# One block for all stages, two down products moved behind the attention's first products, and one residual moved ahead of a normalisation

**Trace summary.** One profiled execution on the slowest core, in us unless ns is written; L12 is line 12 of the kernel. 1 busy time (PEld: TensorE's weight loads), 2 busy tenths in 40 slices (PEclk: granted clock), 3 DMA queues, 4 the chain that ended last, 5 costly groups with the idle time before them and its releaser, 6 DMA issues. The chain is left out here.

```text
span 660.2 us, 11305 instructions
## 1 busy us (share of the span) xinstructions
PE 649.0 (98%) x4061; PEld 561.4 (85%) x4061; DVE 452.5 (69%) x1263; ACT 242.7 (37%) x519; POOL 119.9 (18%) x197
## 2 busy tenths in 40 slices
PE   9999999999999998999999999999999999999998
PEld 5787888978888897999998998878888978889788
DVE  6977586667746557876867867857676765866553
ACT  5423232332333324444445434343233232323321
POOL 1203041241104203321221302101011010110100
PEclk9999999999999999999999999999999999999999
DMA  7470020000000000000000000000100000000001
GB/s 249 154 229 1 1 80 17 1 0 0 0 0 1 1 0 1 1 1 1 1 2 0 3 0 1 1 1 1 33 1 32 7 25 32 0 32 0 32 1 65
DMA packets 17019, 16.72 MB, mean 25 GB/s; under 512 B 1744, under 2 KB 16464, under 8 KB 16976
## 3 DMA queue, kind: packets, MB, share of 16 engines
q1 hardware_dynamic: 15600, 14.33, 6.8%
q10 hardware_dynamic: 1376, 1.84, 0.8%
HBM read 11.96 MB, written 4.19 MB: 24 GB/s over the span
## 5 line engine op out<-in xcount | busy, mean ns | idle before, releaser
L304 PE MATMUL s<-xt_hi,gu_hi 128*128 128x512 f32 x384 | 124.1, 404 | 0.0
L304 PE MATMUL s<-xt_lo,gu_hi 128*128 128x512 f32 x384 | 121.0, 395 | 0.1
L304 PE MATMUL s<-xt_hi,gu_lo 128*128 128x512 f32 x384 | 120.6, 395 | 0.0
L584 DVE TENSOR_TENSOR moe_gu<-moe_sg,s 128x512 f32<-128x512 f32 x96 | 65.7, 684 | 77.6 <-PE s L304 46.8
L498 ACT ACTIVATE moe_h_hi<-moe_hid 128x512 fp32r<-128x512 f32 x96 | 60.7, 632 | 155.2 <-DVE moe_hid L590 154.4
L733 PE MATMUL q<-dn_hi,moe_h_hi 128*128 128x256 f32 x384 | 110.0, 286 | 1.7 <-DVE x L600 0.9
L733 PE MATMUL q<-dn_hi,moe_h_lo 128*128 128x256 f32 x384 | 107.9, 281 | 0.0
L733 PE MATMUL q<-dn_lo,moe_h_hi 128*128 128x256 f32 x384 | 107.7, 281 | 0.0
L304 PEld LDWEIGHTS s<-xt_lo,gu_hi 128*128 128x128 f32 x384 | 72.0, 188 | 17.8 <-DVE xt_lo L237 0.4
L304 PEld LDWEIGHTS s<-xt_hi,gu_lo 128*128 128x128 f32 x384 | 72.0, 187 | 17.6
L304 PEld LDWEIGHTS s<-xt_hi,gu_hi 128*128 128x128 f32 x384 | 68.3, 188 | 15.3 <-issue 0.5
(11 more groups left out here) (203 smaller groups left out, 1058.4 us busy)
## 6 DMA issues: line engine op xcount, KB each, us to landing
x<-in_x SPq DMA_DIRECT2D x7, 512.0 KB, 3.6
out<-x SPq DMA_DIRECT2D x7, 512.0 KB, 2.9
moe_raw_gu<-in_wq SPq DMA_DIRECT2D x3, 512.0 KB, 8.3
moe_raw_gu<-in_proj SPq DMA_DIRECT2D x3, 512.0 KB, 6.0
wq_proj<-in_w_down SPq DMA_DIRECT2D x1, 768.0 KB, 9.9
moe_raw_gu<-in_w_gate ACTq DMA_DIRECT2D x1, 640.0 KB, 5.9
moe_raw_gu<-in_w_up ACTq DMA_DIRECT2D x1, 640.0 KB, 7.9
wk<-in_wk SPq DMA_DIRECT2D x1, 512.0 KB, 3.9
```

What stands on the lines that cost most here:

```text
L304: last = self.nc.tensor.matmul(out, self.w[a][:, k, block_of], b[:, par, k, :], start=i == 0, stop=i == len(terms) - 1)
L584: nc.vector.tensor_tensor(gu[:, fb % 2, :], sg[:, fb % 2, :], up_ps[fb % 2], ALU.mult).then_inc(gu_done, 1)
```

**Starting point.**

| what | value |
| --- | --- |
| time, median of 3 runs | 662.31 us (661.89 to 662.41) |
| profiled execution, its own time | 662.04 us |
| span of the profile | 660.2 us |
| granted TensorE clock | 1.0 |
| TensorE (PE) busy | 649.0 us, 98% |
| weight loads (PEld) busy | 561.4 us, 85% |
| VectorE (DVE) busy | 452.5 us, 69% |
| ScalarE (ACT) busy | 242.7 us, 37% |
| GpSimd (POOL) busy | 119.9 us, 18% |

**Reference program.**

```python
x = x + 0.5 * moe(layernorm(x))        # 8 experts, top 2, softmax over the two scores
x = x + attention(layernorm(x))        # causal, 16 heads summed into one score
x = x + 0.5 * moe(layernorm(x))        # the same weights again

def moe(x):                            # x: 4 x 1024 x 256
    weights = softmax of the top two router scores, zero for the other experts
    hidden = silu(gate(x)) * up(x)     # 8 experts x 96 features
    return down(hidden, weights)

def attention(x):
    Q, K, V = x @ WQ.T + bQ, x @ WK.T + bK, x @ WV.T + bV     # K, V repeated for the heads
    scores = Q K^T over all heads at once, causal
    return softmax(scores) / sqrt(128) @ V @ proj
```

**Patch.** All three stages are written into one block, which is opened ahead of the first. The first mixture leaves its last two down products and their residuals to the attention, which issues the downs behind the products v(0) and y(0), and the residuals behind the VectorE work on them. The second statistics of the attention move ahead of the first normalisation (and their GpSimd part ahead of the low part of the first value). In the second chunk of the first mixture (`late`) the residual of the first tile stands ahead of the normalisation. The buffers of the attention are allocated in another order.

```diff
-def moe_phase(nc, name, x, consts, w, banks, prep, warm, load=None, store=None, fold=None, after=None):
+def moe_phase(nc, block, name, x, consts, w, banks, prep, warm, load=None, store=None, fold=None, after=None):
...
-        block = ctx.enter_context(nc.Block())
+        tail = {}
...
                 if late:
+                    residual(c - 1, 0)
                     prep.normalise(dve, c + 1)
...
                 for k in range(CT):
-                    if not first and not (put_off and last and k >= CT - KD):
+                    if not first and not (put_off and last and k >= CT - KD) and not (late and k == 0):
                         residual(c - 1, k)
...
-            for k in range(CT):
-                if fold is not None and k < len(halves):
+            for k in range(len(halves) if fold is not None else CT):
+                if fold is not None:
...
                 residual(CHUNKS - 1, k)
+            tail["residual"] = residual
...
-            for t in range(CT):
+            for t in range(len(halves) if fold is not None else CT):
                 down(CHUNKS - 1, 1, t)
+            tail["down"] = down
+        return tail
...
-def attention_phase(nc, x, consts, fold, banks, warm, first, prep):
+def attention_phase(nc, block, x, consts, fold, banks, warm, first, prep, rest):
...
-        block = ctx.enter_context(nc.Block())
...
             rstd_of(CT)
+            rstd_of(CT + 1)
             v_low(0)
-            rstd_of(CT + 1)
...
             statistics(CT)
+            statistics(CT + 1)
             normalise(CT)
-            statistics(CT + 1)
             v_value(0)
             y_low(0)
+            for t in range(CT - KD, CT):
+                rest["residual"](CHUNKS - 1, t)
...
             v(0)
             y(0)
+            for t in range(CT - KD, CT):
+                rest["down"](CHUNKS - 1, 1, t)
...
+        block = ctx.enter_context(nc.Block())
+        rest = moe_phase(nc, block, "moe1", x, consts, w, banks, moe1_prep, warm, load=load, fold=fold, after=first)
+        attention_phase(nc, block, x, consts, fold, banks, warm, first, moe2_prep, rest)
```

More of the change, by code:

```diff
@@ L1005, in sem @@
             return ctx.enter_context(nc.semaphore(f"att_{n}"))
+        assert RING == 3
+        xn, v_f = sb("xn", [P, 2, D]), sb("v_f", [P, 2, VW])
+        yt_hi, yt_lo = sb("yt_hi", [P, 2, KD, 2 * P], F32R), sb("yt_lo", [P, 2, KD, 2 * P], F32R)
         stats, mv = sb("stats", [P, RS, 6]), sb("mv", [P, RS, 2])
         veps, rstd = sb("veps", [P, RS]), sb("rstd", [P, RS])
-        xn = sb("xn", [P, 2, D])
-        assert RING == 3
+        neg_max, bias = sb("neg_max", [P, 2]), sb("bias", [P, 2])
+        total, inv = sb("total", [P, 2]), sb("inv", [P, 2])
+        v_hi = sb("v_hi", [P, VR, D], F32R)
+        prob = sb("prob", [P, 2, T])
+        pt_hi, pt_lo = sb("pt_hi", [P, QT, P], F32R), sb("pt_lo", [P, QT, P], F32R)
+        v_lo = sb("v_lo", [P, VR, D], F32R)
         xt_hi, xt_lo = ([prep.buf[n][:, 1, :, :], sb(n, [P, KD, CN], F32R)[:, :, :], prep.buf[n][:, 0, :, :]]
                         for n in ("xt_hi", "xt_lo"))
[L1013 to L1019, removed]
         s_ps, pt_ps = banks["s"], banks["q"][0:2]
@@ L1465, in build @@
                                        for n, arrivals in (("prep1", (sem("x_in"), tile_in)), ("first", ()), ("prep2", ())))
-        moe_phase(nc, "moe1", x, consts, w, banks, moe1_prep, warm, load=load, fold=fold, after=first)
-        attention_phase(nc, x, consts, fold, banks, warm, first, moe2_prep)
+        block = ctx.enter_context(nc.Block())
+        rest = moe_phase(nc, block, "moe1", x, consts, w, banks, moe1_prep, warm, load=load, fold=fold, after=first)
+        attention_phase(nc, block, x, consts, fold, banks, warm, first, moe2_prep, rest)
         out_t = out.rearrange("b (n p) d -> p (b n) d", p=P)
-        moe_phase(nc, "moe2", x, consts, w, banks, moe2_prep, warm, store={"out": out_t, "sem": sem("stored")})
+        moe_phase(nc, block, "moe2", x, consts, w, banks, moe2_prep, warm, store={"out": out_t, "sem": sem("stored")})
 def kernel(**inputs):
```

**Forecast.** TensorE was taken to bound the kernel, busy 649.0 of 660.2 us. 662.31 - 1.6 (block changes) - 1.4 (first value and y waits) - 0.75 (chunk-two residual) = 658.55 us; with refills 658.7, range 658.0 to 660.0.

**Outcome.** The kernel now needs 0.59% less time.

The change takes 658.38 us (median of 4 runs, 657.83 to 659.10) against 662.36 us before (4 runs, 661.89 to 662.78): ratio 0.9941, 95% interval 0.9923 to 0.9958. It is faster by 3.98 us.

What follows compares the result with a forecast made beforehand.

Steps and rivals of the forecast that it cites:

- The second change of block: Between the attention and the second mixture: TensorE's idle after a sequencer's block change goes with one block, 0.8 us.
- the residual: Chunk two, first mixture: fits almost wholly into VectorE's idle gap ahead of the normalisation, third down starts earlier, minus 0.75 us.
- the waits at the attention's start: TensorE's idle for the block change (0.8 us), first value (0.5) and low part of first y (0.9) should vanish.
- a term of 0.15 us for slower first matmuls: Whole kernel: a few first matmuls still pay a refill, which moves the sum from 658.55 to 658.7 us.
- The strongest way to the other side: Block changes cost as much inside one block, residuals stall the attention's start by two downs: 664.4 us; slower given 0.03.
- The changes of block: Either side of the attention: one block takes away both of TensorE's idle stretches of 0.8 us, minus 1.6 us.

**Why the prediction was right.**

**The main cause.** Most of the gain is idle time of TensorE at the attention's start. From the last transposes of the first mixture to the first scores the kernel took 15.37 us and now takes 12.38, with TensorE listed as busy in all 12.38 of them (13.17 of 15.37 before): 3.0 us of the 4.6 us gained between the first down of chunk two and the end. With only the two deferred downs and their residuals put back ahead of the attention's products the stretch took 14.46 us and the kernel 660.19 us, so the deferral alone carries 2.1 us. It works because the chain statistics, reciprocal root on GpSimd, normalisation, value, low part of y, on VectorE in the main, no longer begins behind the last residual: it begins at 241.66 us, under the attention's first products, and has 4.27 us of down products behind these to run under.

**Forecast and measurement.** 658.7 us was forecast, in a range of 658.0 to 660.0, and 658.38 measured. Each mechanism that the forecast named was there. The second change of block (0.8 us forecast, 0.78 measured) and the residual (0.75 and 0.69) were sized well; the waits at the attention's start were not (2.2 us forecast, 3.0 measured), and a term of 0.15 us for slower first matmuls had the wrong sign. That the time came so close is partly luck. A gain of 3.6 us was forecast (its terms give 658.56 us ahead of those 0.15, not 658.55), and the stretches from the second chunk of the first mixture on gained 4.6: 662.36 less 4.6 is 657.8 us, just under the range. The medians show 4.0; the start of the kernel, looked at below, scatters by more than the difference.

The strongest way to the other side that it named, 664.4 us, did not come about: the two changes of block were not paid again inside one block (with three blocks the kernel took 1.9 us more), and the two leftover residuals did not stall the attention, for the second began at 247.73 us and the second value behind it still waited 0.29 us for its own product.

**The waits at the attention's start were sized too small.** The forecast took 0.8 us for the change of block, 0.5 for the first value and 0.9 for the first y from TensorE's list of waits, 2.2 us in all; the stretch shrank by 3.0. The list counts idle from the modelled end of one matmul to the start of the next, and the modelled ends of matmuls in a row overlap: a matmul lasts 0.28 us while the next begins 0.12 us after it. Before, the last down of the mixture began at 245.33 us and the next matmul at 246.40, 1.07 us later where 0.12 is the spacing in a row: 0.95 us lost, not 0.8. A pair of matmuls after such a gap also took 0.48 to 0.51 us in place of 0.40. The forecast added 0.15 us for first matmuls that still pay a refill; the sign was wrong, for a gap that goes takes its refill with it. The Trainium skill, "Perfetto Trace Analysis", section "Tensor Engine Instruction (MATMUL, LD_WEIGHTS)", says that the profiler estimates a matmul's end and does not observe it. The trace before fits that: listed idle of 0.79 us, and 0.95 us by the starts.

**The changes of block.** Forecast: 0.8 us each, gone. With three blocks again and the rest of the change kept, the kernel took 660.29 us and each change of block lengthened its stretch by 1.0 to 1.1 us. But they are not worth that wherever they stand. The forecast summed them as independent of the waits beside them. One block alone, on the kernel before, brought the whole kernel to 661.70 us from 662.51 and only 0.4 us at the attention's start, for the wait for the first value grew from 0.5 to 1.1 us (VectorE's chain ended last there, and had lost only 0.4 us to the change of block). At the second boundary, where the next transposes had their operand ready, the gain stands by itself: from the first scores to the second mixture the four traces with one block took 185.55 to 185.63 us, the three with three blocks 186.40 to 186.64. The 3.0 us at the attention's start are thus 0.4 us for the block; 0.5 us for the order of the statistics (14.96 us with one block alone, 14.46 with the changed kernel and its two downs put back), since the second statistics now run while VectorE waits for the root and no longer stand between the normalisation and the value; and 2.1 us for the deferral. Taken off in another order the shares differ: the block is worth 1.1 us once the deferral is in.

**The residual in chunk two.** Forecast: it fits into VectorE's pause ahead of the normalisation; the third down starts 0.9 us earlier, the fourth is held 0.15 us by the next residual; 0.75 us in all. The third down before, then VectorE and TensorE after the change, in chunk two (start us, us):

```profile
42.92 0.38 PE L733 MATMUL q<-dn_hi,moe_h_hi 128*128 128x256 f32 x1 [0.88 <-DVE x L600]
```

```profile
40.31 0.42 DVE L600 TENSOR_TENSOR x<-q,x 128x256 f32<-128x256 f32 x1
40.65 1.38 DVE L231 TENSOR_SCALAR xn<-x,mv,rstd 128x256 f32<-128x256 f32 x4
...
44.53 0.42 DVE L600 TENSOR_TENSOR x<-q,x 128x256 f32<-128x256 f32 x1
```

```profile
42.49 0.37 PE L735 MATMUL q<-dn_hi,moe_h_hi 128*128 128x256 f32 x1
...
44.58 0.28 PE L735 MATMUL q<-dn_hi,moe_h_lo 128*128 128x256 f32 x1
45.00 0.40 PE L735 MATMUL q<-dn_hi,moe_h_hi 128*128 128x256 f32 x1
```

The normalisation follows the residual without a pause, 0.34 us behind it, as forecast. Counted from the chunk's first down the third comes at 4.94 us, 1.12 us earlier than before (6.06), and the fourth waits for the residual of 44.53 us: 0.42 us between starts where 0.12 is the spacing in a row. The chunk's downs take 9.70 us in place of 10.39: 0.69 us won, where both parts were sized too small and offset each other (1.12 us won at the third down for 0.9, some 0.4 us lost at the fourth for 0.15). With the residual put back behind the normalisation they took 10.39 us again.

**Why the time fell by 4.0 us and not by 4.6.** The stretches behind the start of chunk two sum to 4.6 us, which the measured medians do not show in full. The start up to there scatters from one execution to the next: over seven traces, of the two kernels and their variants, it lies between 36.86 and 37.77 us, and the kernel before alone has shown both ends. The profile of before that the forecast rested on was an early one, that of the change 0.69 us later.

The scatter comes from the first 14 us, whose code the change leaves as it was. In all seven traces the first down of chunk two begins 23.48 or 23.49 us behind the first transposes of the router scores. In five of them these transposes begin 0.05 to 0.06 us after ScalarE has copied the scores, and ScalarE does that only behind a cast of weights that waited 1.1 to 1.2 us for their load. In the other two, the traces with starts at 36.86 and 37.68 us, the copy was done 0.5 and 0.7 us earlier; there the transposes begin 4.45 or 4.46 us behind the first gate product, which begins 3.50 or 3.51 us plus the length of the first fifteen warm-up matmuls into the span. Whether the changed kernels also begin some tenths later on average stays open: there are two traces of the kernel before and five of the others.

**What to carry to other kernels.**

Work whose results the first steps of the next stage do not need (here the last two products of a stage) can be issued behind the first products of that next stage, so that the vector chain these feed runs under it; here two products of 2.13 us each hid a chain that had cost TensorE two waits. Size a removed gap by the distance between matmul starts less the spacing in a row, not by the listed idle. And before summing adjacent waits, see which engine's chain ends last behind them: taking away the first wait alone may only lengthen the second.

**What the hardware showed that was not expected.**

- A change of block costs TensorE about 1.0 us between starts (listed as 0.8), but cost VectorE only 0.4 us between a residual at 245.65 us and the next work at 246.39, where 0.33 is the spacing in a row. With three blocks and the two downs deferred it cost VectorE 0.7 us (241.26 to 242.29 us).
- The first fifteen warm-up matmuls of the kernel took from 4.96 to 6.25 us over seven traces, with a granted clock of 1.00 listed for the first 8 us in all of them. A short warm-up did not always make an early start: the trace with 4.96 us then waited 1.27 us for the router's scores and began chunk two at 37.74 us.
